# Row-group products for the running maxima of a two-layer cross-attention kernel

## The edit

Both chunk products contract 64 rows in place of 128. The queries' high parts of a step are copied by DMA into both partition halves of a small double buffer, q_up; the difference product reads partitions 0 to 63 and the sum product 64 to 127, and the paired keys are only made in the half that is read. The query's remainder no longer enters the maxima. Chunks go two at a time, ahead of tiles 4, 6, 8 and 10, where before they went one at a time ahead of eight tiles; the second difference bank is bank 3, which the row also uses, so the row moves from tile 3 to tile 2. TensorE waits once for a pair, for all that read the pair before. VectorE makes the remainders of tiles 8 and 11 in place of 7 and 10. TensorE's loop over steps becomes one loop for each batch.

```diff
--- before.py
+++ after.py
@@ -41,15 +41,15 @@
 MN = JQ * len(MCH)
 LOWEST = -3.0e38
 AHEAD = 2
-MAX_AT = [0, 1, 3, 4, 6, 7, 9, 10]
+PAIR_AT = [4, 6, 8, 10]
 NEGATE_AT = 11
 KEY_PAIRS_AT = [4, 5, 8, 9, 11, 12]
-ROW_AT = 3
+ROW_AT = 2
 FIRST_ROW = (1, 3)
 ROW_BANK, FIRST_ROW_BANK = 3, 7
 LAG = 3
 VALUES_AT = {t: [t - LAG] for t in range(LAG + 2, LT)} | {LAG: [], LAG + 1: [0, 1]}
-LOW_DVE = [1, 4, 7, 10]
+LOW_DVE = [1, 4, 8, 11]
 LOW_POOL = [t for t in range(LT) if t not in LOW_DVE]
 BANK_OF = [t % 3 for t in range(LT - 1)] + [3]
 SLOT_OF = [t % 4 for t in range(LT - 1)] + [4]
@@ -103,6 +103,7 @@
         wsc = sb("wsc", [P, 4, 4])
         mxp = sb("mxp", [P, MN])
         mark = sb("mark", [P, MN])
+        q_up = sb("q_up", [P, 2, QB], BF16)
         negw = sb("negw", [P, P + JQ], BF16)
         rsum = sb("rsum", [P, JQ])
         psum = stack.enter_context(nc.psum_tensor("psum", [P, 8, 512], F32))
@@ -221,7 +222,8 @@
 
 
         d_x, d_ctx, d_rope = sem("d_x"), sem("d_ctx"), sem("d_rope")
-        d_att = [[sem(f"d_att{l}_{n}") for n in range(6)] for l in range(2)]
+        d_q_up = [sem(f"d_q_up{n}") for n in range(2)]
+        d_att = [[sem(f"d_att{l}_{n}") for n in range(5)] for l in range(2)]
         d_ff0, d_rot, d_gate, d_up, d_down, d_route, d_out = (
             sem(n) for n in ("d_ff0", "d_rot", "d_gate", "d_up", "d_down", "d_route", "d_out"))
         const_set = sem("const_set")
@@ -306,6 +308,10 @@
 
             return k1[:, b * LK:b * LK + PK], k1[:, b * LK + LK - PK:b * LK + LK]
 
+        def dif_bank(c):
+
+            return (6, ROW_BANK)[c % 2]
+
         def dve_bank(c):
 
             return (7, 5)[c % 2]
@@ -315,6 +321,14 @@
 
         @block.sync
         def _(sp):
+            def queries_up(l):
+                sp.wait_ge(q_copy[l], H * TH)
+                for n in range(STEPS):
+                    if n >= 2:
+                        sp.wait_ge(sum_ready[l], (n - 1) * MN)
+                    for lo in (0, D):
+                        sp.dma_start(q_up[lo:lo + D, n % 2, :], q2[0:D, n * QB:n * QB + QB]).then_inc(d_q_up[n % 2], 16)
+
             sp.dma_start(x[:, :, :], x_d.rearrange("(i p) c -> p i c", p=P)).then_inc(d_x, 16)
             a = att_d[0]
             sp.dma_start(qrT, a["qrT"]).then_inc(d_att[0][0], 16)
@@ -325,18 +339,19 @@
             sp.dma_start(kcqT, a["kcq"]).then_inc(d_att[0][2], 16)
             sp.dma_start(wq, a["wq"]).then_inc(d_att[0][3], 16)
             sp.dma_start(kvw[0], a["kv"]).then_inc(d_att[0][4], 16)
-            sp.dma_start(wos[0], a["wo"]).then_inc(d_att[0][5], 16)
+            sp.dma_start(wos[0], a["wo"]).then_inc(d_att[0][4], 16)
 
             sp.wait_ge(k_turned, len(KV_GROUPS))
             for n in range(3):
                 sp.dma_start(w_f[n], ffn0_d[n]).then_inc(d_ff0, 16)
 
+            queries_up(0)
             sp.wait_ge(pv_done[0], STEPS * LT)
             a = att_d[1]
             sp.dma_start(qrT, a["qrT"]).then_inc(d_att[1][0], 16)
             sp.dma_start(krT[1], a["krT"]).then_inc(d_att[1][1], 16)
             sp.dma_start(kvw[1], a["kv"]).then_inc(d_att[1][4], 16)
-            sp.dma_start(wos[1], a["wo"]).then_inc(d_att[1][5], 16)
+            sp.dma_start(wos[1], a["wo"]).then_inc(d_att[1][4], 16)
             sp.dma_start(wq, a["wq"]).then_inc(d_att[1][3], 16)
             sp.dma_start(kcq, a["kcq"]).then_inc(d_att[1][2], 16)
 
@@ -348,6 +363,7 @@
             for n in range(2):
                 sp.dma_start(gw_f[n], ffn1_d["gate"][:, n, :]).then_inc(d_gate, 16)
 
+            queries_up(1)
             sp.wait_ge(pv_done[1], STEPS * LT)
             for n in range(2):
                 sp.dma_start(uw_f[n], ffn1_d["up"][:, n, :]).then_inc(d_up, 16)
@@ -553,7 +569,7 @@
                     act.wait_ge(row_ready[l], it + 1)
                     nc.scalar.activation(q2[D:V1, ds(it * QB, QB)], psum[D:V1, at, :], ACT.Copy).then_inc(row_set[l], 1)
 
-                def chunk(it, c, first=False, at=6):
+                def chunk(it, c, at, first=False):
 
                     act.wait_ge(dif_ready[l], it * MN + c + 1)
                     if not first or c >= 4:
@@ -562,8 +578,10 @@
 
                 def step(it, more=True, last=False):
                     for t in range(LT):
-                        if t in MAX_AT and more:
-                            chunk(it + AHEAD, MAX_AT.index(t))
+                        if t in PAIR_AT and more:
+                            for n in range(2):
+                                c = 2 * PAIR_AT.index(t) + n
+                                chunk(it + AHEAD, c, at=dif_bank(c))
                         act.wait_ge(st_ready[l], it * LT + t + 1)
                         if 4 <= t < LT - 1:
 
@@ -782,8 +800,7 @@
                                          start=False, stop=True, skip_group_check=True)
                 elif kind == "N":
                     if g == 0:
-                        pe.wait_ge(d_att[l][4], 16)
-                        pe.wait_ge(d_att[l][5], 16)
+                        pe.wait_ge(d_att[l][4], 32)
                         if l == 1:
                             pe.wait_ge(o_mm[0], TT)
                     for j in range(4):
@@ -892,19 +909,24 @@
                         output(completes(u))
 
             def attention(l):
-                def max_chunks(it, c, first=False):
-
-                    for own in range(2):
-                        read, ready = ((dif_set, dif_ready), (mx_read, sum_ready))[own]
-                        at = first_banks(it, c)[own] if first else (6, dve_bank(c))[own]
-                        if not first:
-                            pe.wait_ge(read[l], it * MN + c - own)
-                        elif it * MN + c >= 3:
-                            pe.wait_ge(read[l], it * MN + c - 2)
-                        j = c // len(MCH)
-                        pe.matmul(psum[:, at, 0:MW], q1[:, ds(it * QB + j * P, P)],
-                                  (k_dif, k_sum)[own][:, ds(it // 8 * PK + MCH[c % len(MCH)], MW)],
-                                  start=True, stop=True).then_inc(ready[l], 1)
+                def max_chunks(it, b, slot, c, first=False):
+
+                    if not first and c % 2 == 0:
+                        pe.wait_ge(dif_set[l], it * MN + c)
+                        pe.wait_ge(mx_read[l], it * MN + c)
+                    elif not first and c == 1:
+                        pe.wait_ge(row_set[l], it)
+                    elif first and it * MN + c >= 3:
+                        pe.wait_ge(dif_set[l], it * MN + c - 2)
+                        pe.wait_ge(mx_read[l], it * MN + c - 2)
+                    if c == 0:
+                        pe.wait_ge(d_q_up[slot], 16 * (l * STEPS + 2 - slot) + 16 * it)
+                    banks = first_banks(it, c) if first else (dif_bank(c), dve_bank(c))
+                    at, keys = c // len(MCH) * P, b * PK + MCH[c % len(MCH)]
+                    pe.matmul(psum[:, banks[0], 0:MW], q_up[0:D, slot, at:at + P], k_dif[0:D, keys:keys + MW],
+                              start=True, stop=True).then_inc(dif_ready[l], 1)
+                    pe.matmul(psum[:, banks[1], 0:MW], q_up[D:P, slot, at:at + P], k_sum[D:P, keys:keys + MW],
+                              start=True, stop=True).then_inc(sum_ready[l], 1)
 
                 def max_row(it, first=False, at=ROW_BANK):
 
@@ -953,10 +975,14 @@
                                          start=False, stop=t == LT - 1, skip_group_check=True)
                     last.then_inc(pv_done[l], 1)
 
-                def step(it, first=False, more=True, last=False):
+                def step(it, b, k, first=False, last=False):
+                    ahead = b + (k + AHEAD) // 8
                     for t in range(LT):
-                        if t in MAX_AT and more:
-                            max_chunks(it + AHEAD, MAX_AT.index(t))
+                        if t in PAIR_AT and ahead < BATCH:
+                            for n in range(2):
+                                max_chunks(it + AHEAD, ahead, k % 2, 2 * PAIR_AT.index(t) + n)
+                        if t == LT - 1 and ahead < BATCH:
+                            pe.wait_ge(dif_set[l], (it + AHEAD) * MN + MN)
                         scores(it, t, first, last)
                         if t == ROW_AT and not last:
                             max_row(it + 1, first=first)
@@ -975,18 +1001,20 @@
                     for c in range(MN):
                         if (n, c) == FIRST_ROW:
                             max_row(0, first=True, at=FIRST_ROW_BANK)
-                        max_chunks(n, c, first=True)
+                        max_chunks(n, 0, n % 2, c, first=True)
                 pe.wait_ge(mx_read[l], AHEAD * MN)
                 pe.wait_ge(dif_set[l], AHEAD * MN)
                 pe.wait_ge(row_set[l], 1)
-                step(0, first=True)
-                step(1)
-                pe.wait_ge(kp_set[l], 2 * BATCH)
-                with pe.Fori(1, (STEPS - AHEAD) // 2) as pair:
```

(26 more changed lines are left out.)

## What the kernel has to compute

```python
# per layer; kv_r is the rotated context (b, 1601, 64)
q_r = jnp.einsum('bshq,hqr->bhsr', q_big, W_qr)
k_r = jnp.einsum('bld,hdr->bhlr', kv_r, W_kr)
scores = jnp.einsum('bhsr,bhlr->bhsl', q_r, k_r)
attn = jax.nn.softmax(scores, axis=-1)
ctx_c = jnp.einsum('bhsl,bld->bhsd', attn, kv_r)
```

## Where the time went without the edit

| | |
|---|---|
| time, median of 3 | 1455.38 us |
| profiled execution: its own time, its span | 1451.53 us, 1449.4 us |
| busy over the span: TensorE, ScalarE, VectorE, GpSimd | 92%, 70%, 65%, 53% |
| from 300 to 360 us (attention of layer 0): TensorE | 58.56 of 60.00 us |
| same stretch: ScalarE | 53.41 us |
| same stretch: GpSimd, VectorE | 41.04 us, 35.51 us |
| granted TensorE clock there | 1.00 (2.4 GHz) |
| chunk pairs in the attention: 2 products each | 512 in the loops and ahead of them |

### One profiled run, no edit

How to read it: one execution, slowest core, us unless ns; L and a number is a source line. 1 busy time by engine, 2 the same in 40 slices (tenths; PEclk the granted TensorE clock), 3 DMA queues, 4 the chain that set the end, 5 groups by cost and what they waited for, 6 DMA issues and landing times.

```text
span 1449.4 us, 47233 instructions
## 1 busy us (share of the span) xinstructions
PE 1337.4 (92%) x15534; PEld 870.7 (60%) x15788; DVE 935.0 (65%) x2668; ACT 1016.2 (70%) x1818; POOL 768.7 (53%) x709
## 2 busy tenths in 40 slices
PE   6998999999999998677998899999999999879998
PEld 6644666666666667344333566666666666745554
DVE  6678556556556556778987855555555555675565
ACT  2678888888888884453666888888888888631111
POOL 5154666666666672001886567667667667620000
PEclk9999999999999999889999999999999999979999
DMA  9200000000000005000001000000000000300000
GB/s 302 87 2 2 2 0 0 0 0 0 0 0 0 0 1 204 0 1 30 1 0 48 14 2 0 0 0 0 0 0 0 0 0 1 130 1 1 0 16 15
DMA packets 5887, 31.19 MB, mean 22 GB/s; under 512 B 841, under 2 KB 2889, under 8 KB 3529
## 3 DMA queue, kind: packets, MB, share of 16 engines
q1 hardware_dynamic: 5828, 30.35, 6.0%
HBM read 29.30 MB, written 1.05 MB: 21 GB/s over the span
## 4 chain that ended last, share of the span: by engine, by line
POOL 39%; PE 24%; issue 23%; DVE 7%; ACT 3%; POOLq 1%; DMA 1%; SPq 0%; DVEq 0%; ACTq 0%
POOL r_w L419 38%; PE psum L1096 2%; PE psum L1097 2%; PE psum L1095 2%; PE psum L829 1%; PE psum L831 1%; PE psum L830 1%; PE psum L1128 1%; PE psum L870 1%; POOLq L418 1%; PE psum L761 1%; PE psum L1131 1%; PE psum L1130 1%; DVE pr L1205 1%; PE psum L872 1%
## 5 line engine op out<-in xcount | busy, mean ns | idle before, releaser
L419 POOL TENSOR_TENSOR r_w<-pr 128x512 bf16<-128x512 f32 x512 | 540.9, 1058 | 290.1 <-ACT pr L572 277.2
L572 ACT ACTIVATE pr<-psum 128x512 f32<-128x512 f32 x768 | 456.8, 597 | 85.3 <-PE psum L931 54.8
L952 PE MATMUL psum<-v,r_w 128*128 (+2 forms) x3328 | 380.5, 192 | 0.0
L948 PE MATMUL psum<-v,pr 128*128 (+1 forms) x3072 | 355.6, 193 | 4.3 <-DVE r_ctx L1254 2.8
L950 PE MATMUL psum<-v,pr 128*128 (+1 forms) x3072 | 351.4, 193 | 0.0
L948 PEld LDWEIGHTS psum<-v,pr 128*128 128x128 bf16 x3072 | 288.5, 97 | 102.3 <-issue 37.3
L931 PE MATMUL psum<-r_q,k 65*128 (+2 forms) x832 | 316.9, 381 | 19.5 <-issue 9.3
L950 PEld LDWEIGHTS psum<-v,pr 128*128 128x128 bf16 x3072 | 283.4, 97 | 69.6
L952 PEld LDWEIGHTS psum<-v,r_w 128*128 128x128 bf16 (+1 forms) x3328 | 307.4, 98 | 0.0
L1223 DVE CUSTOM_DVE_ANT_0 r_w<-psum,r_w 128x401 bf16<-128x401 f32 x512 | 293.7, 577 | 0.4 <-issue 0.3
L561 ACT ACTIVATE r_w<-psum 128x401 bf16<-128x401 f32 x512 | 258.8, 508 | 14.9 <-PE psum L905 6.7
(11 more groups left out here) (263 smaller groups left out, 2249.7 us busy)
## 6 DMA issues: line engine op xcount, KB each, us to landing
r_q<-in_wq SPq DMA_DIRECT2D x2, 2048.0 KB, 21.5
r_q<-in_kcq SPq DMA_DIRECT2D x2, 1536.0 KB, 21.3
r_w<-in_ff SPq DMA_DIRECT2D x3, 1024.0 KB, 8.4
r_q<-in_down SPq DMA_DIRECT2D x2, 1088.0 KB, 11.9
r_w<-in_gate SPq DMA_DIRECT2D x2, 1056.0 KB, 6.3
r_q<-in_up SPq DMA_DIRECT2D x2, 1056.0 KB, 6.4
r_ctx<-in_wo SPq DMA_DIRECT2D x1, 2048.0 KB, 32.3
r_q<-in_wo SPq DMA_DIRECT2D x1, 2048.0 KB, 12.4
```

The source lines that it names most:

```text
L419: nc.gpsimd.tensor_tensor(exp_low[0:rows, slot, :], exp_f[slot][0:rows], exp_high[slot][0:rows], ALU.subtract).then_inc(low_pool[l], 1)
L572: nc.scalar.activation(exp_f[SLOT_OF[t]][0:ROWS[t]], psum[0:ROWS[t], BANK_OF[t], :], ACT.Exp).then_inc(exp_done[l], 1)
L948: pe.matmul(psum[:, 4, at:at + V1], high, vt[:, 0:V1], start=t == 0 and j == 0, stop=False, skip_group_check=True)
L952: last = pe.matmul(psum[:, 4, at:at + V1], low, vt[:, 0:V1], start=False, stop=t == LT - 1, skip_group_check=True)
```

## A guess before measuring

TensorE was taken to set the attention stage's pace, ScalarE close behind. Pair cycles of 6.7 us, 6.2 for the rest and 0.3 for switches were taken as 13.1 against 13.4; 60 steps save 18 us: 1438 us, between 1408 and 1474.

## Measured

New time over old: 1.0038, so close to no change.

The changed kernel takes 1459.93 us (median of 20 runs, 1456.26 to 1464.05) against 1455.20 us before (20 runs): a ratio of 1.0038, 95% interval 1.0027 to 1.0049. It is slower by about 5 us.

The account below looks back on a forecast made before the run.

Parts of the forecast that it names:

- The way to the slower side that the forecast named: Attention steps: halves do not overlap or changes cost more than an emptying; cycles 2.5 us, period 13.7, 1473 us; slower 0.26.
- that only the steps of the loop change, and all 60 alike: Attention steps: period from 13.4 to 13.1 us, 0.3 us less in each of 60 steps, 18 us.
- Halves side by side: TensorE's chunk products: if both 64-row halves run together, a step loses 8 x 0.17 = 1.4 us of TensorE.
- Entry and exit: TensorE between whole and halved array: eight changes cost up to 1.3 us a step, of which some 0.3 is not hidden.
- The round through three engines: From one chunk pair to the next through TensorE, ScalarE and VectorE: 2.2 us, three such cycles 6.7 us a step.
- the other stretch: TensorE from the pair ahead of tile 10 to that ahead of tile 4, with a row-copy wait: about 6.2 us.
- 12.9 us of rounds and rest: Attention step: three pair cycles of 6.7 us plus about 6.2 us from tile 10's pair to tile 4's, 0.5 less.
- The base of the step: Attention step before the change: 119 chunks in 200 us, eight to a step, give a period of 13.4 us.

## Review

### Why the prediction was wrong

The forecast was 1438 us, between 1408 and 1474, with 57% on faster. The time, 1459.93 us, is inside the range and on the other side: 0.38% slower. The main cause is the start of the two attention stages, which lost 17.9 us in the traces and was in no term of the sum, against a gain of the later steps of 10.2 us where 18 were forecast. With the whole array and no wait for the copy at the start alone, the changed kernel takes 1450.59 us, faster than before by 0.26% (interval 0.10 to 0.42%). The way to the slower side that the forecast named, halves that do not overlap or dearer switches, is not what happened.

- **The step that failed: that only the steps of the loop change, and all 60 alike.** The sum was 0.3 us times 60. It took the 16 chunks that each layer makes ahead of its first step at nothing, and the first steps as like the others. Of the 17.9 us lost there, 5.2 go by before the first chunk, 2.9 in these chunks, and 9.8 in the first steps behind them.
- **The wait for the copy.** The queries must be copied by DMA into both halves before the first product, and nothing hides it: TensorE waited 4.1 and 8.5 us, where before it waited 2.6 and 4.8 for the paired keys. With this wait put back into the kernel with the whole-array start, the time goes from 1450.59 to 1455.92 us: 5.3 us (6.7 by the ratios to before). In layer 1 the copies stand in the queue behind 2 MB of weights, and took up to 5.2 us to land instead of the median of 2.0; how much of the 8.5 us that makes was not tried apart.
- **The first steps.** In a layer's first step VectorE makes six key-pair operations beside two chunks in a row, and the change moved one of its remainders next to them, from tile 10 to tile 11. TensorE waits 2.2 us for this remainder in each layer, where its longest wait for one was 0.4 before; with the old whole-array products in the new order it still waits 2.0. With VectorE's maxima cut short the first steps lost 2.4 us and not 9.8. Which part of the order costs this, the two chunks in a row or the moved remainder, was not tried.
- **The clock at the start, also left out.** With the products side by side TensorE's clock was at 1.2 GHz through almost all the chunks ahead of step 0 and until 17 and 18 us behind the first of them, and it fell again in the first steps. With extra work for TensorE up to the first chunk it still fell once the side-by-side products ran; with whole-array products it was at 2.4 GHz within 5.8 us at the latest. Whether the idle time or the half-used array brings it down is open, and so is its exact price. By an estimate it is some 2 us a layer: over ten starts of this kernel and of its variants in the new order with VectorE's work whole, the first steps of a layer took 32.6 to 34.3 us where up to 4.1 us of them ran at 1.2 GHz, and 35.3 to 36.4 us where 6.4 us or more did; before they took 31.0 and 31.2 us, all at 2.4 GHz. What the row-group start costs in all beyond the wait is 2.6 us by the ratios, not clear of noise.
- **Halves side by side: right.** The two products start within 0.02 us of each other. They are worth 0.48 us a step, 28 us in all, measured against the old products in the new order (1478.74 us). By the Trainium skill, TensorE: Matmul & The Clock Gate, Part 3, products in different tiles of the array run at the same time; the trace agrees.
- **What the new order costs: left out.** With the old products in the new order a step takes 13.89 us, 0.31 more than before, and the kernel 1478.74 us against 1453.32: the row groups first pay for this.
- **Entry and exit: right in kind and somewhat smaller.** Eight emptyings at up to 0.16 us were 1.3 us of TensorE a step; measured are 0.09 in and 0.10 out, 0.8 us. This agrees with TensorEngine Tiling (Array Packing), Key Properties, in the Trainium skill, by which a change of tiling mode drains TensorE.
- **The round through three engines: right, and longer than taken.** Three rounds of 2.2 us were forecast, 6.7 in all; they are 2.74, 2.36 and 2.28, 7.4 in all. The first is the longest because ScalarE has the row copy and an exponential to do before the first pair, which the sum had placed in the other stretch. That stretch took 6.0 us, where 6.2 and 0.3 for the switches were forecast. The step is 13.41 us instead of 13.1. With VectorE's share of the round cut short the step is 13.02 and the kernel takes 1433.89 us, so the round is what sets it.
- **A slip in the sum.** 12.9 us of rounds and rest and 0.3 for the switches make 13.2, not the 13.1 that was taken; by its own terms the forecast was 0.2 us a step, 12 us in all.
- **The base of the step: a little off.** 13.4 us was read off a count in a stretch; the instruction that VectorE runs once a step comes every 13.37 and 13.79 us in turn, 13.58 on average, because a turn of TensorE's loop costs 0.4 us. The changed kernel hides this turn in its waits. So the gain is 0.17 us a step and not zero.

### What to carry to other kernels

Cost a change to a pipelined loop in three places: in the loop, where it starts, and where it ends. The first steps can carry work that no later step has, and what is moved next to that work waits there. What is fetched ahead for nothing in the loop is waited for in full at the start, and there the way of before can be kept for the few products concerned: that alone turned this change from 0.4% slower to 0.3% faster. When a product is halved, ask next which round of hand-overs the engine is in: here TensorE's own share fell and a round of TensorE, ScalarE and VectorE, with no free bank between, took over.

### What the runs showed of the hardware

- The same chunks ahead of step 0 ran at another clock in row groups than in the whole array. In eight whole-array starts the clock never fell while they ran, and where it had fallen before (six of the eight) it was back at 2.4 GHz 2.6 to 5.8 us behind the first. In six starts with the products side by side it fell while they ran in four, also where TensorE had worked without a break up to the first of them, and it came back only 16 to 18 us behind the first. The cause within TensorE is not shown.
- Behind a wait of TensorE of 1.8 to 2.2 us just after a layer's first step the clock fell to 1.2 GHz for 3 to 7 us in seven of twelve cases; in the kernel before, whose waits in these steps are 0.7 us at most, it did not fall there.
- Going from whole-array to half-array products and back costs 0.09 and 0.10 us at full clock (0.12 against 0.03 us from start to start, and 0.27 against 0.17).
- One turn of TensorE's loop costs about 0.4 us in the kernel before, where the engine hardly ever waits (13.79 against 13.37 us), and nothing in the changed kernel, where it waits anyway (13.41 throughout). With the old products in the new order the steps in the loop took 13.97 us and those written out 13.63.
